# Candidate attention on eight cores: the first chunk's stores on ScalarE's queue, the third chunk's rows ahead of the last candidates' second group, late factors by groups

## The chip, the cores and the metric

The kernel runs as one program on the 8 cores of one Trainium2 chip; each core works on 64 of 512 batches. The time is the device time of the slowest core in microseconds (us). A difference within 0.2% can't be told from no change for this kernel.

## The reference

For each batch there are 64 candidate vectors and 64 clicked vectors of 256 floats, and a mask for each. The reference, cut to what matters:

```python
v_c = W1[:, :d].T @ w2
v_h = W1[:, d:].T @ w2
bias = jnp.dot(w2, b1) + b2[0]
scores = einsum('bcd,d->bc', cand, v_c)[:, :, None] + einsum('bhd,d->bh', clicked, v_h)[:, None, :] + bias
scores = where(mask_hist[:, None, :], scores, finfo.min)
weights = softmax(scores, axis=-1)
weights = where(mask_cand[:, :, None], weights, 0.0)
user_vector = einsum('bch,bhd->bcd', weights, clicked)
```

A candidate's own score is the same over the whole softmax row, so every row of a batch is the same weighted sum of the clicked vectors ("the user"), scaled by a factor of the candidate: the kernel computes the user once per batch and writes 64 scaled copies of it. The candidates are still read in full, since the factor carries the rounding of score plus top.

## The kernel before

The 64 batches of a core are four chunks (0 to 3) of 16 batches, each with two groups of 8 batches; a tile of a chunk is 128 partitions by 8 rows of 256 floats, rows 0 to 3 being group 0 and rows 4 to 7 group 1. Each load or store moves one group of one chunk: 512 KB.

SP issues all loads first, in the order `w1`, clicked 0, clicked 1, candidates 0, clicked 2, candidates 1, clicked 3, candidates 2, candidates 3, and then all eight stores in the order of chunks and groups (line 281), each after a wait for its rows. So the stores of chunk 0 stand behind all loads on SP's queue.

The scores are dot products of each row with `v_h` or `v_c`. VectorE does most of them (lines 398 and 407, one row each); a few rows are multiplied on GpSimd (lines 307 and 313) and summed on ScalarE (lines 650 and 656). `POOLED_CLICKED` and `POOLED_CAND` say which. From the clicked scores VectorE finds the masked scores (L416), the top of each batch (L423, L429, L433, L438) and the exponents (L443); ScalarE takes exponentials (L676, `terms`). VectorE places them as `weights` (L450), TensorE sums the clicked vectors with them into `user_ps` (L606), ScalarE copies that (L680), and TensorE spreads each user over the partitions of its batch into `wide_ps` (L621). TensorE also sums the terms over a batch (L596), VectorE adds these over rows (L457, `add_sums`).

The candidates' factor of a chunk (`factors`, on GpSimd, four small steps L322 to L329 over 8 rows) waits for all candidate scores of the chunk; ScalarE takes the exponential (L684, `c_factor`). VectorE makes the divisor (L463), its inverse (L468), for chunks 2 and 3 also the masked factor (L472) and the scale (L478); for chunks 0 and 1 GpSimd makes the scale (L335, L339). A row of the output is then `wide_ps` times its scale ("taking" a row): ScalarE takes single rows (L692), and for group 0 of chunks 2 and 3 VectorE takes all four rows in one instruction (L486).

The order on each engine is written out by hand, and semaphores tie the engines together. At the end VectorE ran:

```python
cand_dots(LAST, 0, 1)
place_weights(LAST)
cand_dots(LAST, 1, 4)
times_sum(LAST - 1)
keep_factor(LAST - 1)
cand_dots(LAST, 4, 5)
invert(LAST - 1)
cand_dots(LAST, 5, None)
late_scale(LAST - 1)
take_group(LAST - 1, 0)
add_sums(LAST)
```

and after it the divisor, factor, inverse, scale and taking of chunk 3.

Of the kernel before, what the change touches and what calls it, by code (L numbers as in the profile page):

```python
# [20 lines left out]
POOLED_CLICKED = ((0, 1, 4), (0, 1, 4), (0, 1, 4), (0, 1, 4))  # L21
POOLED_CAND = ((0, 1, 4), (0, 4), (0, 4), (0, 4))
VECTOR_TAKES = ((2, 0), (3, 0))
# [6 lines left out]
def candidate_attention_kernel(  # L30
# [43 lines left out]
    with ExitStack() as ctx:  # L74
# [9 lines left out]
        def sem(name):  # L84
            return ctx.enter_context(nc.semaphore(name))
# [137 lines left out]
        users_ready = sem("users_ready")  # L223
        c_dots = sem("c_dots")
        c_topped = sem("c_topped")
        c_returned = sem("c_returned")
# [31 lines left out]
        def _(sp):  # L258
# [16 lines left out]

            for k in range(CHUNKS):
                for g in range(GROUPS):
                    half = slice(g * ROWS, (g + 1) * ROWS)
                    rows_taken, rows = taken(k, g)
                    sp.wait_ge(rows_taken, rows)  # L280
                    sp.dma_start(out_v[k][:, g], out_sb[k][:, half, :]).then_inc(stored, 16)
# [3 lines left out]
        def _(pool):  # L285
# [31 lines left out]
            def factors(k):  # L317
# [11 lines left out]
                nc.gpsimd.tensor_scalar(c_held[k][:], c_lift[k][:], SLACK, 0.0, ALU.min, ALU.max).then_inc(c_ready, 1)  # L329

            def row_scale(k):
                pool.wait_ge(factor_ready, k + 1)
                if k == 0:
                    pool.wait_ge(masks_ready, 2)
                nc.gpsimd.tensor_tensor(c_kept[k][:], c_factor[k][:], keep[:, k * PAIRS:(k + 1) * PAIRS],  # L335
                                        ALU.mult).then_inc(factor_kept, 1)
                pool.wait_ge(factor_kept, k + 1)
                pool.wait_ge(divisor_inverted, k + 1)
                nc.gpsimd.tensor_tensor(scale[k][:], c_kept[k][:], inv_divisor[k], ALU.mult).then_inc(scale_ready, 1)  # L339
# [6 lines left out]
            for k in range(2, CHUNKS):  # L346
# [4 lines left out]
                cand_products(k - 1)  # L351
            factors(LAST - 1)
            cand_products(LAST)
            factors(LAST)

        @block.vector
        def _(dve):
# [46 lines left out]
            def cand_dots(k, lo, hi):  # L404
                for i in own(POOLED_CAND[k])[lo:hi]:
# [3 lines left out]
                        op0=ALU.mult, op1=ALU.add, accum_out=s_c[k][:, i:i + 1])  # L409
                if hi is None:  # L410
                    last.then_inc(c_dots, 1)
# [48 lines left out]
            def times_sum(k):  # L460
                dve.wait_ge(factor_ready, k + 1)
                dve.wait_ge(sums_added, k + 1)
                nc.vector.tensor_tensor(by_group(divisor[k][:]), by_group(c_factor[k][:]), over_rows(batch_sum[k]),  # L463
                                        ALU.mult).then_inc(divisor_ready, 1)

# [4 lines left out]
            def keep_factor(k):  # L470
                dve.wait_ge(factor_ready, k + 1)
                nc.vector.tensor_tensor(c_kept[k][:], c_factor[k][:], keep_ps[:, k * PAIRS:(k + 1) * PAIRS],  # L472
                                        ALU.mult).then_inc(late_factor_kept, 1)

# [50 lines left out]
            for k in range(2, CHUNKS):  # L525
                clicked_dots(k, 0, 1)
                place_weights(k - 1)
                clicked_dots(k, 1, 4)
                add_sums(k - 1)
                clicked_dots(k, 4, None)  # L530
                times_sum(k - 2)
                invert(k - 2)
                cand_dots(k - 1, 0, 1)
                mask_scores(k)
                cand_dots(k - 1, 1, 2)
                top_of_rows(k)
# [8 lines left out]
            place_weights(LAST)  # L545
            cand_dots(LAST, 1, 4)
            times_sum(LAST - 1)
            keep_factor(LAST - 1)
            cand_dots(LAST, 4, 5)
            invert(LAST - 1)  # L550
            cand_dots(LAST, 5, None)
            late_scale(LAST - 1)
            take_group(LAST - 1, 0)
            add_sums(LAST)
            times_sum(LAST)
            keep_factor(LAST)
# [81 lines left out]
        def _(act):  # L638
# [43 lines left out]
            def cand_exponentials(k):  # L682
                act.wait_ge(c_ready, k + 1)
                nc.scalar.activation(c_factor[k][:], c_held[k][:], ACT.Exp, scale=-1.0).then_inc(factor_ready, 1)  # L684

            def take_users(k, lo, hi):
                scale_known, chunks = scaled(k)
                act.wait_ge(scale_known, chunks)
                for i in range(lo, hi):
                    if i in (lo, ROWS):  # L690
                        act.wait_ge(users_ready, GROUPS * k + i // ROWS + 1)  # L691
                    nc.scalar.activation(out_sb[k][:, i, :], wide_of(k, i // ROWS), ACT.Copy,  # L692
                                         scale=scale[k][:, i:i + 1]).then_inc(users_taken, 1)

            for n in range(len(POOLED_CLICKED[1])):
                sum_clicked(1, n)
# [6 lines left out]
            for k in range(2, CHUNKS):  # L703
                sum_clicked(k, 0)
                sum_clicked(k, 1)
                cand_exponentials(k - 2)
                sum_clicked(k, 2)
                keep_users(k - 1)
                for n in range(len(POOLED_CAND[k - 1])):
                    take_users(k - 2, 2 * n, 2 * n + 2)  # L710
                    sum_cand(k - 1, n)
                clicked_exponentials(k)
                if k < LAST:
# [4 lines left out]
            for n in range(len(POOLED_CAND[LAST])):  # L718
                sum_cand(LAST, n)
            keep_users(LAST)  # L720
            take_users(LAST - 1, ROWS, PAIRS - 1)
            cand_exponentials(LAST)
            take_users(LAST - 1, PAIRS - 1, PAIRS)
            take_users(LAST, ROWS, PAIRS)
# [43 lines left out]
```

## Time and profile before

| | |
|---|---|
| median of 3 runs | 46.77 us (46.74 to 46.78) |
| the profiled execution | 46.53 us |
| its span, slowest core (core 5) | 44.7 us; the other cores 43.0 to 44.7 |
| busy in the span | PE 29.4, DVE 27.0, ACT 24.1, POOL 20.6 us |
| DMA | 13.16 MB, 294 GB/s over the span; 8.92 MB read, 4.19 MB written |

The span runs from the first to the last instruction of a core; the profiled execution's time is 1.8 us longer than the span. A busy share is an average over stages with different limits: no engine is busy for more than two thirds of the span, and the rows of a stage say which wait ends last there.

### The profile page before, as it was taken

How to read it: one execution, taken by the hardware profiler on the slowest of the kernel's cores; microseconds unless marked ns; L12 is line 12 of the kernel's file. 1: busy time of each engine (PE TensorE's matmuls, PEld its weight loads, DVE VectorE, ACT ScalarE, POOL GpSimd, SP SyncE). 2: the span in 40 equal slices, each digit the busy share in tenths (PEclk: the TensorE clock that was granted, in tenths of full speed). 3: DMA queues.
4: the chain of work that ended last, by engine and by line, in shares of the span. 5: the costliest groups of instructions: out<-in, count | busy, mean ns of one | idle time of the engine just before them, and what ended most of it. 6: DMA issues, size and time to landing. Idle time of an engine off the chain costs nothing. (4 is left out here: it accounts for less than half of the span.)

```text
span 44.7 us, 771 instructions; the slowest of 8 cores (43.0 to 44.7 us)
## 1 busy us (share of the span) xinstructions
PE 29.4 (66%) x184; PEld 21.8 (49%) x184; DVE 27.0 (60%) x153; ACT 24.1 (54%) x86; POOL 20.6 (46%) x51
## 2 busy tenths in 40 slices
PE   0999299999999297997597004975935969800000
PEld 0997187799999146973495002244603248200000
DVE  2000499948729678993999007629999994780000
ACT  0480002079174287274599943546997999493000
POOL 4830000694855774978382009783907935000000
PEclk9999999999999999999999997555555555555555
DMA  0496969999798999999999999999737547998990
GB/s 0 95 320 219 287 146 282 326 293 330 282 330 315 377 322 344 322 337 366 352 315 326 267 293 425 352 392 403 322 150 297 201 179 315 352 407 348 403 366 7
DMA packets 3798, 13.16 MB, mean 294 GB/s; under 512 B 594, under 2 KB 594, under 8 KB 3794
## 3 DMA queue, kind: packets, MB, share of 16 engines
q1 hardware_dynamic: 3600, 13.11, 84.9%
q14 instruction: 3, 0.02, 0.3%
q10 hardware_dynamic: 194, 0.01, 0.3%
q8 instruction: 1, 0.02, 0.1%
HBM read 8.92 MB, written 4.19 MB: 293 GB/s over the span
## 5 line engine op out<-in xcount | busy, mean ns | idle before, releaser
L307 POOL TENSOR_TENSOR pool_product<-clicked,v_h 128x256 f32<-128x256 f32 x12 | 8.8, 744 | 10.6 <-DMA clicked<-in_clicked_dram 9.9
L692 ACT ACTIVATE out<-wide_ps,scale 128x256 f32<-128x256 f32 x24 | 9.8, 470 | 1.5 <-POOL scale L339 0.9
L398 DVE CUSTOM_DVE_ANT_0 product<-clicked,v_h_ps 128x256 bf16<-128x256 f32 x20 | 7.8, 413 | 4.3 <-DMA clicked<-in_clicked_dram 4.3
L606 PE MATMUL user_ps<-clicked,weights 128*32 128x256 f32 x64 | 6.0, 509 | 5.2 <-DVE weights L450 5.2
L565 PE MATMUL wide_ps<-ones 128*128 128x128 f32 x54 | 8.4, 325 | 1.2 <-POOL ones L286 1.2
L407 DVE CUSTOM_DVE_ANT_0 cand<-cand,v_c_ps 128x256 f32<-128x256 f32 x23 | 9.0, 405 | 0.0
L565 PEld LDWEIGHTS wide_ps<-ones 128*128 128x128 f32 x54 | 7.9, 236 | 1.2 <-POOL ones L286 1.2
L621 PE MATMUL wide_ps<-user,spread_to 128*128 128x256 f32 x16 | 6.4, 540 | 2.3 <-ACT user L680 2.3
L650 ACT ACTIVATE product<-pool_product 128x256 bf16<-128x256 f32 x12 | 5.0, 415 | 4.3 <-POOL pool_product L307 4.3
L313 POOL TENSOR_TENSOR cand<-cand,v_c 128x256 f32<-128x256 f32 x9 | 6.4, 729 | 1.3 <-DMA cand<-in_cand_dram 1.3
L606 PEld LDWEIGHTS user_ps<-clicked,weights 128*32 128x32 f32 x64 | 2.1, 132 | 7.7 <-DVE weights L450 6.3
L621 PEld LDWEIGHTS wide_ps<-user,spread_to 128*128 128x128 f32 x16 | 3.7, 257 | 3.1 <-ACT user L680 2.7
L656 ACT ACTIVATE cand<-cand 128x256 f32<-128x256 f32 x9 | 3.8, 419 | 0.9 <-POOL cand L313 0.8
L627 PEld LDWEIGHTS user_ps<-ones 128*128 128x128 f32 x24 | 3.0, 192 | 0.1
L627 PE MATMUL user_ps<-ones 128*128 128x128 f32 x24 | 3.0, 275 | 0.0
L596 PEld LDWEIGHTS sums_ps<-terms,same_batch 128*128 128x128 f32 x8 | 1.6, 250 | 2.4 <-issue 2.4
L660 ACT ACTIVATE v_h<-v_h_ps 128x256 f32<-128x256 f32 x1 | 0.4, 383 | 4.3 <-PE v_h_ps L572 4.3
L572 PE MATMUL v_h_ps<-w_sb,w_wide 128*128 128x256 f32 x4 | 2.1, 674 | 0.9 <-DVE w_wide L363 0.9
L363 DVE COPY w_wide<-vectors_sb 128x256 f32<-128x256 f32 x1 | 0.3, 294 | 3.9 <-DMA vectors_sb<-in_vectors_dram 3.9
L486 DVE TENSOR_TENSOR out<-wide_ps,scale 128x1024 f32<-128x1024 f32 x2 | 2.4, 1224 | 0.1
L650 ACT ACTIVATION_READ_ACCUMULATOR product<-pool_product 128x1 f32 x12 | 2.3, 188 | 0.0
L643 ACT ACT_TABLE_LOAD x1 | 1.3, 1283 | 1.7 <-PEq L757 1.7
(61 smaller groups left out, 36.8 us busy)
## 6 DMA issues: line engine op xcount, KB each, us to landing
clicked<-in_clicked_dram SPq DMA_DIRECT2D x8, 512.0 KB, 12.0
cand<-in_cand_dram SPq DMA_DIRECT2D x8, 512.0 KB, 18.4
out_dram<-out SPq DMA_DIRECT2D x8, 512.0 KB, 3.6
w_sb<-in_w_dram SPq DMA_DIRECT2D x1, 512.0 KB, 3.7
vectors_sb<-in_vectors_dram ACTq DMA_DIRECT2D x1, 2.0 KB, 4.2
masks_u<-in_masks_dram ACTq DMA_DIRECT2D x1, 8.0 KB, 4.7
bias_terms<-in_b_dram ACTq DMA_DIRECT2D x1, 0.0 KB
```

Source lines behind the costliest of these rows:

```text
L307: nc.gpsimd.tensor_tensor(pool_product[k][:, n, :], clicked_sb[k][:, i, :], v_h[:], ALU.mult).then_inc(h_multiplied, 1)
L313: nc.gpsimd.tensor_tensor(cand_sb[k][:, i, :], cand_sb[k][:, i, :], v_c[:], ALU.mult).then_inc(c_multiplied, 1)
L398: last = nc.vector.tensor_tensor_reduce(out=product[k][:, i, :], in0=clicked_sb[k][:, i, :], in1=v_h_ps, scale=1.0, scalar=0.0, op0=ALU.mu ...
L407: last = nc.vector.tensor_tensor_reduce(out=cand_sb[k][:, i, :], in0=cand_sb[k][:, i, :], in1=v_c_ps, scale=1.0, scalar=0.0, op0=ALU.mult, ...
L486: nc.vector.tensor_tensor(out_sb[k][:, rows, :], wide_of(k, g).unsqueeze(1).to_broadcast(wide), scale[k][:, rows].unsqueeze(2).to_broadcas ...
L565: nc.tensor.matmul(wide_ps[0][:, 0:P], ones[:, 0:P], ones[:, 0:P], start=True, stop=True)
L606: nc.tensor.matmul(user_ps[c * STRIP:(c + 1) * STRIP, 0:D], weights[k][:, i, :], clicked_sb[k][:, i, :], start=(half == 0), stop=(half == ...
L621: nc.tensor.matmul(wide_of(k, g), spread_to[:, g, :], user[k][:], start=True, stop=True).then_inc(users_ready, 1)
L627: nc.tensor.matmul(user_ps[:, 0:P], ones[:, 0:P], ones[:, 0:P], start=True, stop=True)
L650: nc.scalar.activation(product[k][:, i, :], pool_product[k][:, n, :], ACT.Copy, accum_out=s_h[k][:, i:i + 1]).then_inc(h_summed, 1)
L656: nc.scalar.activation(cand_sb[k][:, i, :], cand_sb[k][:, i, :], ACT.Copy, accum_out=s_c[k][:, i:i + 1]).then_inc(c_summed, 1)
L692: nc.scalar.activation(out_sb[k][:, i, :], wide_of(k, i // ROWS), ACT.Copy, scale=scale[k][:, i:i + 1]).then_inc(users_taken, 1)
```

## The change

Five edits, in the words of the code. (1) The two stores of chunk 0 leave SP's list and are issued by ScalarE (`store_first`): group 0's after chunk 1's last pooled candidate sum, group 1's after chunk 3's first pooled clicked sum. (2) In the last stretch VectorE takes group 0 of chunk 2 ahead of rows 4 to 7 of the last candidates. (3) The factors of chunks 2 and 3 are made group by group in three steps each instead of four over the chunk (`late_factors`); the clamp at zero, which was a `max` in the fourth step, becomes a `min` with 1 after the exponential, in the two products that use the factor. (4) In chunk 3 one candidate row (row 4) goes from GpSimd and ScalarE to VectorE. (5) `add_sums` of the chunk before is moved from the middle of the clicked scores to behind the masked scores. Some takings of rows on ScalarE change places.

```diff
-POOLED_CAND = ((0, 1, 4), (0, 4), (0, 4), (0, 4))
+POOLED_CAND = ((0, 1, 4), (0, 4), (0, 4), (0,))
...
-            for k in range(CHUNKS):
+            for k in range(1, CHUNKS):
                 for g in range(GROUPS):
...
+            def late_factors(k, g):
+                pooled = [i for i in POOLED_CAND[k] if i < (g + 1) * ROWS]
+                pool.wait_ge(c_group_dots, GROUPS * VECTOR_SCALES.index(k) + g + 1)
+                pool.wait_ge(c_summed, count(POOLED_CAND, k) + len(pooled))
+                pool.wait_ge(top_kept, k + 1)
...
+                nc.gpsimd.tensor_tensor(c_top[k][:, rows], s_c[k][:, rows], top_rows, ALU.add).then_inc(late_topped, 1)
...
+                nc.gpsimd.tensor_tensor(c_back[k][:, rows], c_top[k][:, rows], s_c[k][:, rows],
+                                        ALU.subtract).then_inc(late_returned, 1)
...
+                nc.gpsimd.tensor_scalar(c_held[k][:, rows], c_back[k][:, rows], top_wide[k][:, g:g + 1], SLACK,
+                                        ALU.subtract, ALU.min).then_inc(late_held, 1)
...
-            factors(LAST - 1)
+            for g in range(GROUPS):
+                late_factors(LAST - 1, g)
             cand_products(LAST)
-            factors(LAST)
+            for g in range(GROUPS):
+                late_factors(LAST, g)
...
-                nc.vector.tensor_tensor(by_group(divisor[k][:]), by_group(c_factor[k][:]), over_rows(batch_sum[k]),
-                                        ALU.mult).then_inc(divisor_ready, 1)
+                nc.vector.scalar_tensor_tensor(out=by_group(divisor[k][:]), in0=by_group(c_factor[k][:]), scalar=1.0,
+                                               in1=over_rows(batch_sum[k]), op0=ALU.min,
+                                               op1=ALU.mult).then_inc(divisor_ready, 1)
...
-                clicked_dots(k, 1, 4)
-                add_sums(k - 1)
-                clicked_dots(k, 4, None)
+                clicked_dots(k, 1, None)
                 times_sum(k - 2)
                 invert(k - 2)
                 cand_dots(k - 1, 0, 1)
                 mask_scores(k)
+                add_sums(k - 1)
...
-            cand_dots(LAST, 1, 4)
+            cand_dots(LAST, 1, 2)
             times_sum(LAST - 1)
             keep_factor(LAST - 1)
-            cand_dots(LAST, 4, 5)
+            cand_dots(LAST, 2, 3)
             invert(LAST - 1)
-            cand_dots(LAST, 5, None)
             late_scale(LAST - 1)
             take_group(LAST - 1, 0)
             add_sums(LAST)
+            cand_dots(LAST, 3, None)
...
+            def store_first(g):
+                rows_taken, rows = taken(0, g)
+                act.wait_ge(rows_taken, rows)
+                act.dma_start(out_v[0][:, g], out_sb[0][:, g * ROWS:(g + 1) * ROWS, :]).then_inc(stored, 16)
...
                 sum_clicked(k, 0)
+                if k == LAST:
+                    store_first(1)
                 sum_clicked(k, 1)
...
+                if k == 2:
+                    store_first(0)
                 clicked_exponentials(k)
...
+            take_users(LAST - 1, ROWS, ROWS + 1)
             keep_users(LAST)
-            take_users(LAST - 1, ROWS, PAIRS - 1)
+            take_users(LAST - 1, ROWS + 1, PAIRS)
             cand_exponentials(LAST)
-            take_users(LAST - 1, PAIRS - 1, PAIRS)
             take_users(LAST, ROWS, PAIRS)
```

On ScalarE, in the middle of the program (sums of chunk 1's candidates, then exponentials of chunk 2, takings of chunk 0, sums of chunk 3's clicked rows), the order before was:

```order
L692 ACTIVATE out0<-wide_ps0,scale0 128x256 x2
L656 ACTIVATE cand1,s_c1<-cand1 128x256
L676 ACTIVATE terms2<-exponent2 128x8
L692 ACTIVATE out0<-wide_ps1,scale0 128x256 x4
L650 ACTIVATE product3,s_h3<-pool_product3 128x256 x2
L684 ACTIVATE c_factor1<-c_held1 128x8
L650 ACTIVATE product3,s_h3<-pool_product3 128x256
```

and is now:

```order
L722 ACTIVATE out0<-wide_ps0,scale0 128x256 x2
L683 ACTIVATE cand1,s_c1<-cand1 128x256
L729 DMA out_0_dram<-out0 128x1024
L703 ACTIVATE terms2<-exponent2 128x8
L722 ACTIVATE out0<-wide_ps1,scale0 128x256 x4
L677 ACTIVATE product3,s_h3<-pool_product3 128x256
L729 DMA out_0_dram<-out0 128x1024
L677 ACTIVATE product3,s_h3<-pool_product3 128x256
L714 ACTIVATE c_factor1<-c_held1 128x8
L677 ACTIVATE product3,s_h3<-pool_product3 128x256
```

The two DMA rows are new, and the exponentials (`terms2`) and the second clicked sum stand one DMA issue later.

On VectorE, from the divisor of chunk 2 to the end of the last candidates (`ISA cand3` is one row's dot product, `ISA s_c3` the reading of its sum), the order before was:

```order
L463 TENSOR_TENSOR divisor2<-c_factor2,v_c_ps 128x8
L472 TENSOR_TENSOR c_kept2<-c_factor2,v_c_ps 128x8
L407 ISA cand3,s_c3<-cand3,v_c_ps 128x256
L407 ISA s_c3 128x1
L468 RECIPROCAL v_c_ps<-divisor2 128x8
L407 ISA cand3,s_c3<-cand3,v_c_ps 128x256
L407 ISA s_c3 128x1
L478 TENSOR_TENSOR scale2<-c_kept2,v_c_ps 128x8
L486 TENSOR_TENSOR out2<-wide_ps0,scale2 128x1024
L457 TENSOR_REDUCE v_c_ps<-sums_ps 128x2
```

and is now:

```order
L488 SCALAR_TENSOR_TENSOR divisor2<-c_factor2,v_c_ps 128x8
L498 SCALAR_TENSOR_TENSOR c_kept2<-c_factor2,v_c_ps 128x8
L430 ISA cand3,s_c3<-cand3,v_c_ps 128x256
L430 ISA s_c3 128x1
L494 RECIPROCAL v_c_ps<-divisor2 128x8
L505 TENSOR_TENSOR scale2<-c_kept2,v_c_ps 128x8
L513 TENSOR_TENSOR out2<-wide_ps0,scale2 128x1024
L482 TENSOR_REDUCE v_c_ps<-sums_ps 128x2
L430 ISA cand3,s_c3<-cand3,v_c_ps 128x256
L430 ISA s_c3 128x1
L430 ISA cand3,s_c3<-cand3,v_c_ps 128x256
L430 ISA s_c3 128x1
```

The taking of `out2` stood behind the last of six rows; now four of seven rows stand behind it.

On GpSimd, from the factors of chunk 2 to the end, the order before was:

```order
L322 TENSOR_TENSOR c_top2<-s_c2,top_wide2 128x8
L324 TENSOR_TENSOR c_back2<-c_top2,s_c2 128x8
L326 TENSOR_TENSOR c_lift2<-c_back2,top_wide2 128x8
L329 TENSOR_SCALAR c_held2<-c_lift2 128x8
L313 TENSOR_TENSOR cand3<-cand3,v_c 128x256 x2
L322 TENSOR_TENSOR c_top3<-s_c3,top_wide3 128x8
L324 TENSOR_TENSOR c_back3<-c_top3,s_c3 128x8
L326 TENSOR_TENSOR c_lift3<-c_back3,top_wide3 128x8
L329 TENSOR_SCALAR c_held3<-c_lift3 128x8
```

and is now:

```order
L344 TENSOR_TENSOR c_top2<-s_c2,top_wide2 128x4
L346 TENSOR_TENSOR c_back2<-c_top2,s_c2 128x4
L349 TENSOR_SCALAR c_held2<-c_back2,top_wide2 128x4
L344 TENSOR_TENSOR c_top2<-s_c2,top_wide2 128x4
L346 TENSOR_TENSOR c_back2<-c_top2,s_c2 128x4
L349 TENSOR_SCALAR c_held2<-c_back2,top_wide2 128x4
L317 TENSOR_TENSOR cand3<-cand3,v_c 128x256
L344 TENSOR_TENSOR c_top3<-s_c3,top_wide3 128x4
L346 TENSOR_TENSOR c_back3<-c_top3,s_c3 128x4
L349 TENSOR_SCALAR c_held3<-c_back3,top_wide3 128x4
L344 TENSOR_TENSOR c_top3<-s_c3,top_wide3 128x4
L346 TENSOR_TENSOR c_back3<-c_top3,s_c3 128x4
L349 TENSOR_SCALAR c_held3<-c_back3,top_wide3 128x4
```

Each chunk's four steps over 8 rows became two times three steps over 4, and the second group's three steps of chunk 3 are the last rows.

## Rows read from the trace of the kernel before

**Rows 1.** Spans of the cores: from first to last instruction, and mean granted clock of TensorE.

```profile
core 1: 44.7 us, clock 0.786
...
core 5: 44.7 us, clock 0.807
```

**Rows 2.** Core 5, busy time by stretch; the last two columns are DMA share and GB/s.

```profile
24.00:28.00 4.00, 0.84 (x11) 0.44 (x13) 1.50 (x10) 2.69 (x10) 1.20 (x2) 0.94 0.97 327
...
33.00:34.00 1.00, 0.00 (x0) 0.00 (x0) 0.96 (x8) 0.99 (x6) 0.30 (x2) 0.50 0.27 111
...
39.00:43.00 4.00, 0.00 (x0) 0.00 (x0) 1.06 (x1) 1.57 (x4) 0.00 (x0) 0.50 0.96 387
```

**Rows 3.** Core 5, timeline of SP's store issues: start, duration (us).

```profile
24.22 0.35 SPq L281 DMA_DIRECT2D out_dram<-out  x1
...
40.08 0.92 SPq L281 DMA_DIRECT2D out_dram<-out  x2
```

**Rows 4.** Core 5, line 281 (all eight stores): from issue to landing.

```profile
DMA to landing us min/median/max: 2.9/3.6/9.3
```

**Rows 5.** Core 5, line 281, the two issues of 40.0 to 41.0 us.

```profile
DMA to landing us min/median/max: 3.1/3.4/3.7
```

**Rows 6.** Core 1, line 281, the two issues of 39.0 to 40.1 us.

```profile
L281 SPq DMA_DIRECT2D out_dram<-out x2: 332/332/332, 39.4 to 40.0; - x2
...
DMA to landing us min/median/max: 3.7/4.0/4.3
```

**Rows 7.** Core 5, line 267, the issues of 10.96 to 12.5 us: both halves of `cand3`.

```profile
L267 SPq DMA_DIRECT2D cand<-in_cand_dram x2: 672/857/1042, 11.0 to 12.1; - x2
...
DMA to landing us min/median/max: 21.3/21.4/21.5
```

**Rows 8.** Core 5, timeline, a DMA issue on ScalarE's queue.

```profile
1.26 0.44 ACTq L640 DMA_DIRECT2D masks_u<-in_masks_dram  x1
```

**Rows 9.** The page's DMA issues: KB each, us from issue to landing.

```profile
masks_u<-in_masks_dram ACTq DMA_DIRECT2D x1, 8.0 KB, 4.7
```

**Rows 10.** Core 5, line 262, the three issues of 1.2 to 2.2 us.

```profile
L262 SPq DMA_DIRECT2D clicked<-in_clicked_dram x3: 422/423/429, 1.2 to 2.2; - x3
...
DMA to landing us min/median/max: 6.8/8.1/9.1
```

**Rows 11.** Core 5, timeline of VectorE: start, duration, line; idle time before in brackets.

```profile
29.94 0.17 DVE L457 TENSOR_REDUCE v_c_ps<-sums_ps 128x2 f32<-128x8 f32 x1 [1.17 <-PE sums_ps L596]
...
30.96 0.23 DVE L416 SCALAR_TENSOR_TENSOR v_c_ps<-s_h,bias_sb,v_c_ps 128x8 f32<-128x8 f32 x1
...
33.39 0.41 DVE L407 CUSTOM_DVE_ANT_0 cand<-cand,v_c_ps 128x256 f32<-128x256 f32 x1
...
35.90 0.16 DVE L478 TENSOR_TENSOR scale<-c_kept,v_c_ps 128x8 f32<-128x8 f32 x1
...
36.10 1.23 DVE L486 TENSOR_TENSOR out<-wide_ps,scale 128x1024 f32<-128x1024 f32 x1
...
37.24 0.17 DVE L457 TENSOR_REDUCE v_c_ps<-sums_ps 128x2 f32<-128x8 f32 x1
...
38.12 0.16 DVE L463 TENSOR_TENSOR divisor<-c_factor,v_c_ps 128x8 f32<-128x8 f32 x1 [0.72 <-ACT c_factor L684]
```

**Rows 12.** Core 5, timeline of GpSimd.

```profile
37.37 0.20 POOL L326 TENSOR_TENSOR c_lift<-c_back,top_wide 128x8 f32<-128x8 f32 x1
...
37.65 0.19 POOL L329 TENSOR_SCALAR c_held<-c_lift 128x8 f32<-128x8 f32 x1
```

**Rows 13.** Core 5, timeline of ScalarE.

```profile
24.37 0.21 ACT L656 ACTIVATION_READ_ACCUMULATOR cand<-cand 128x1 f32 x1
...
27.88 0.19 ACT L650 ACTIVATION_READ_ACCUMULATOR product<-pool_product 128x1 f32 x1
...
30.24 0.19 ACT L650 ACTIVATION_READ_ACCUMULATOR product<-pool_product 128x1 f32 x1
...
36.39 0.19 ACT L656 ACTIVATION_READ_ACCUMULATOR cand<-cand 128x1 f32 x1
```

More of the change, by code:

```diff
@@ L224, in candidate_attention_kernel @@
         c_dots = sem("c_dots")
+        c_group_dots = sem("c_group_dots")
+        late_topped = sem("late_topped")
+        late_returned = sem("late_returned")
+        late_held = sem("late_held")
         c_topped = sem("c_topped")
@@ L329, in factors @@
                 nc.gpsimd.tensor_scalar(c_held[k][:], c_lift[k][:], SLACK, 0.0, ALU.min, ALU.max).then_inc(c_ready, 1)
+            def late_factors(k, g):
[3 more added lines that the diff above has]
+                pool.wait_ge(top_kept, k + 1)
+                n = GROUPS * VECTOR_SCALES.index(k) + g + 1
+                rows = slice(g * ROWS, (g + 1) * ROWS)
+                top_rows = top_wide[k][:, g:g + 1].to_broadcast([P, ROWS])
+                nc.gpsimd.tensor_tensor(c_top[k][:, rows], s_c[k][:, rows], top_rows, ALU.add).then_inc(late_topped, 1)
+                pool.wait_ge(late_topped, n)
+                nc.gpsimd.tensor_tensor(c_back[k][:, rows], c_top[k][:, rows], s_c[k][:, rows],
+                                        ALU.subtract).then_inc(late_returned, 1)
+                pool.wait_ge(late_returned, n)
+                nc.gpsimd.tensor_scalar(c_held[k][:, rows], c_back[k][:, rows], top_wide[k][:, g:g + 1], SLACK,
+                                        ALU.subtract, ALU.min).then_inc(late_held, 1)
             def row_scale(k):
@@ L409, in cand_dots @@
                         op0=ALU.mult, op1=ALU.add, accum_out=s_c[k][:, i:i + 1])
-                if hi is None:
+                    if k in VECTOR_SCALES and i in (own(POOLED_CAND[k])[-1], [n for n in own(POOLED_CAND[k]) if n < ROWS][-1]):
+                        last.then_inc(c_group_dots, 1)
+                if hi is None and k not in VECTOR_SCALES:
                     last.then_inc(c_dots, 1)
@@ L471, in keep_factor @@
                 dve.wait_ge(factor_ready, k + 1)
[L472 to L473 removed]
+                nc.vector.scalar_tensor_tensor(out=c_kept[k][:], in0=c_factor[k][:], scalar=1.0,
+                                               in1=keep_ps[:, k * PAIRS:(k + 1) * PAIRS], op0=ALU.min,
+                                               op1=ALU.mult).then_inc(late_factor_kept, 1)
             def late_scale(k):
@@ L682, in cand_exponentials @@
             def cand_exponentials(k):
-                act.wait_ge(c_ready, k + 1)
+                if k in VECTOR_SCALES:
+                    act.wait_ge(late_held, GROUPS * (VECTOR_SCALES.index(k) + 1))
+                else:
+                    act.wait_ge(c_ready, k + 1)
                 nc.scalar.activation(c_factor[k][:], c_held[k][:], ACT.Exp, scale=-1.0).then_inc(factor_ready, 1)
```

## The prediction, made before the changed kernel ran

> **What bounds the kernel now.** I first read the spans: cores 1 and 5 end last, both at 44.7 us [rows 1]; the profiled execution took 46.53 us, so about 1.8 us lie outside the span and I take them as unchanged. All sums below are for core 5 in that execution.
>
> Next the end of the span, read from SP's store issues and their landings. The last two stores are issued together, at 40.08 and some 0.6 us later [rows 3], and land 3.1 and 3.7 us after their issues [rows 5]: at 43.2 and 44.4, and the span ends 0.3 us later. A store that has the DMA engines to itself lands in 2.9 us, the least of the eight [rows 4]. In the last stretch stores move 387 GB/s [rows 2], so the 0.524 MB of one store take 1.35 us of that 2.9, and data begin to move about 1.55 us after the issue. So the end is: issue of chunk 3's first store, 2.9 us, 1.2 us for the second store behind it (43.2 to 44.4), 0.3 us. That is 4.4 us from issue to end with an empty queue. Core 5 needed 44.7 - 40.08 = 4.6, so hardly 0.2 us of its end is a backlog of earlier stores. Core 1 needed more: its pair was issued at 39.4 and 40.0 and landed 3.7 and 4.3 us later [rows 6], so 44.7 - 39.4 = 5.3, of which 0.9 us is backlog.
>
> What sets the issue at 40.08 is seen in VectorE's timeline [rows 11]. It starts the last candidates' rows at 33.39, does the six rows by 35.90, then the scale, the taking of chunk 2's group 0 at 36.10 (1.23 us), the sums at 37.24, and is idle for 0.72 us until the divisor of chunk 3 at 38.12, which waits for ScalarE's exponential. From the divisor to the store are 40.08 - 38.12 = 1.96 us. The exponential hangs on GpSimd's four factor steps, and these on the last pooled sum on ScalarE, over at 36.39 + 0.19 = 36.58 [rows 13].
>
> Last the loads. The DMA engines are never idle while loads run: 0.97 of the time at 327 GB/s between 24 and 28 us; afterwards there are holes, 0.27 between 33 and 34 [rows 2]. The two halves of the last candidates are issued at 11.0 and 12.1 us and land 21.3 and 21.5 us later, at 32.3 and 33.6 [rows 7]. So VectorE's start on them at 33.39 comes only 1.1 us after the first half has landed. Chunk 0's stores, issued from 24.22 on, stand behind these loads on the same queue: the largest landing time of a store is 9.3 us [rows 3, 4].
>
> **The change, part by part.** Call S the start of the last candidates on VectorE.
>
> *From S to the store of chunk 3's group 0.* Before: 40.08 - 33.39 = 6.69 us. Now, in the new order: the six rows with what stands between them, 35.90 - 33.39 = 2.51; the seventh row that GpSimd gives away, 0.41; scale, taking and sums, which now stand ahead of the second group's rows, 36.10 - 35.90 = 0.20 and 37.24 - 36.10 = 1.14 and about 0.09 [rows 11]. Before, the factor loop through GpSimd and ScalarE ran beside the taking, from 36.58 to 38.12 = 1.54 us, and only 0.72 of it was seen as idle time. Now the last row's dot product comes after the taking, so nothing is left on VectorE to cover the loop, and it is paid in full: 1.54 less one GpSimd step, 37.65 - 37.37 = 0.28 [rows 12], so 1.26. Then 1.96 to the store. The sum is 2.51 + 0.41 + 1.43 + 1.26 + 1.96 = 7.57. The products that now clamp are three-operand instructions; the nearest of that form took 0.23 [rows 11] where the divisor took 0.16, so 0.07 for each of the two before the last scale: 7.7 us, or 1.0 us more than before. The taking of group 0 of chunk 2 ends some 1.1 us earlier, counted from S, which removes backlog that core 5 hardly has.
>
> *When S comes.* `add_sums` behind the masked scores removes VectorE's wait of 1.17 us on TensorE's sums [rows 11]. But the masked scores need ScalarE's sum of chunk 3's last pooled clicked row, over at 30.24 + 0.19 = 30.43 [rows 13], and stood at 30.96 [rows 11]: at most 0.5 us comes through. With undelayed loads S could be 33.39 - 0.5 = 32.9, and never before the landing at 32.3.
>
> *What the stores do to the loads.* Before, they cost the loads nothing. Now group 0's is issued right after chunk 1's last pooled sum, 24.37 + 0.21 = 24.6, and group 1's after chunk 3's first, about 28.1 [rows 13]; with the 1.55 us of start their data move from about 26.2 and 29.7, both before the landing at 32.3. The trace of before has no large store beside loads. Two bounds: nothing, if the stores only fill time that loads lose; and 2 x 1.35 = 2.7 us, if every byte of a store pushes a load back. Nearest is this: the mask load, on ScalarE's queue, was issued at 1.26 and landed after 4.7 us, while the quickest of the loads issued by SP at 1.2 to 2.2 took 6.8 us [rows 8 to 10]; so a transfer on ScalarE's queue does not wait for what SP's queue holds, it takes turns with it. For turns, the price is near the upper bound. Something comes off: loads run at 327 where stores reach 387 GB/s, so (387 - 327) / 387 = 15% of the engines' time is lost to waiting and may be filled, 0.9 us of the 6.1 us from 26.2 to 32.3. I take 2.7 - 0.9 = 1.8 us.
>
> On this the Trainium skill (DMA: Bandwidth & Descriptors, section Queues, rings and completion order) says that ScalarE and SP each own one ring on the same 16 engines, and that an engine goes round between its rings packet by packet; the mask load agrees with that. By the rule alone the whole 2.7 us would count, and the time would be 0.9 us above my forecast.
>
> So the landing is at 32.3 + 1.8 = 34.1, and S = 34.1: VectorE, ready at 32.9, now waits about 1.2 us there. The second half lands at 33.6 plus at most 2.7 = 36.3, and is needed at S + 2.9 = 37.0, behind the taking: its delay is covered, unless S comes earlier than that.
>
> *What is hidden.* Each DMA issue holds ScalarE for 0.44 us [rows 8]. The first delays the exponentials of chunk 2, but VectorE waits for clicked 3 there anyway; the second delays clicked sums that wait for loads. Without that cover each would cost up to 0.4 us. Three factor steps instead of four for chunk 2 and one pooled row less relieve GpSimd and ScalarE, neither of which ends last there now.
>
> **The sum.** S 34.1 + 7.7 = 41.8 for the store's issue, + 4.4 = 46.2 for the end of the span, 1.5 us after 44.7. On the median of 46.77 (0.24 above the profiled execution) that is 48.3 us.
>
> **Rivals.**
> *The stores fill only lost time.* Loads are late by 0 to 0.8 us; S = 32.9 to 33.1. End 32.9 + 7.7 + 4.4 = 45.0, or 47.1 us with 0.3 to 0.5 us lost to the longer chain alone. For it: the 15% of lost engine time; against it: the engines' share of 0.97.
>
> *Faster: the backlog was the bound.* With chunk 0's stores gone from SP's queue and chunk 2's group 0 stored earlier, the last pair meets empty engines in each core. Where the backlog is 0.9 us, as in core 1, the tail gives back nearly all of the 1.0 us of the chain, and the earlier S comes on top: 0.4 to 0.5 us less than before, 46.3 us. It decides if S comes at 44.7 - 4.4 - 7.7 = 32.6 or earlier in core 5, that is if loads are late by less than 0.3 us and VectorE gains more than I let through. Against it: that landing cannot be before 32.3, and every byte of delay is seen.
>
> *No change.* The two cancel, at a delay of some 0.5 us with all of the backlog gone in the core that ends last: 46.8 us.
>
> *All of the delay.* 2.7 us late and nothing filled: S = 35.0, end 47.1, 49.2 us.
>
> **How the numbers follow.** A difference within 0.2% (0.1 us) can't be told from no change. Late loads (47.6 to 49.2, the last rival in it): 0.62, and its middle is the forecast of 48.3. Stores filling lost time: 0.19 (46.9 to 47.6). No change: 0.06. Faster: 0.13. So slower 0.81, same 0.06, faster 0.13. The range reaches from 46.5, inside the faster case, to 49.3, which takes in the upper bound of the delay.
>
> **What the changed kernel's profile would show.** VectorE idle ahead of the first dot product of `cand3`, released by the candidates' DMA; the second half's landing near 35.5; idle time of about 1.3 us ahead of the last divisor, released by ScalarE's exponential; last pair of stores issued near 41.8 and 42.3, landing 2.9 and about 3.6 us later. Chunk 0's stores should land some 4 us after their issue instead of 8 to 9. I am wrong if the candidates land when they did before, if VectorE does not wait for them, or if cores with a backlog of 0.9 us were the rule and set the end.

## The result, and the profile after

The changed kernel took 47.52 us (median; 46.99 to 48.82) beside 46.78 us for the kernel before on the same chip. Its ratio to before is 1.017, 95% interval 1.010 to 1.023; run again on another chip the same kernel gave 1.011 (1.002 to 1.019). So the change makes the kernel slower, by some 0.5 to 0.8 us, a third to a half of the 1.5 us that was forecast. Ratios here leave out disturbed executions (one die longer at a lower clock, or over 1.5% above the fastest of the kernel); two profiles below fell in one, and that with the stores back on SP is read whole, since its dies agree (44.4 and 44.2 us), that with the stores issued late mostly in core 1, which ends like most others.

The profiled execution took 47.41 us, and core 6 ends last. Its span:

```profile
core 6: 45.4 us, clock 0.830
```

[rows 1] had 44.7 us for the slowest cores, so the span has grown by 0.7 us. VectorE's timeline of core 6 (start, duration; in brackets the idle time ahead and what ended it) answers to [rows 11]:

```profile
32.03 0.17 DVE L468 TENSOR_TENSOR exponent<-v_c_ps,top_wide 128x8 f32<-128x8 f32 x1
33.19 0.42 DVE L430 CUSTOM_DVE_ANT_0 cand<-cand,v_c_ps 128x256 f32<-128x256 f32 x1 [0.99 <-DMA cand<-in_cand_dram]
...
34.22 0.41 DVE L430 CUSTOM_DVE_ANT_0 cand<-cand,v_c_ps 128x256 f32<-128x256 f32 x1
...
34.56 0.21 DVE L494 RECIPROCAL v_c_ps<-divisor 128x8 f32<-128x8 f32 x1
34.87 0.16 DVE L505 TENSOR_TENSOR scale<-c_kept,v_c_ps 128x8 f32<-128x8 f32 x1
35.07 1.22 DVE L513 TENSOR_TENSOR out<-wide_ps,scale 128x1024 f32<-128x1024 f32 x1
36.37 0.17 DVE L482 TENSOR_REDUCE v_c_ps<-sums_ps 128x2 f32<-128x8 f32 x1
36.45 0.41 DVE L430 CUSTOM_DVE_ANT_0 cand<-cand,v_c_ps 128x256 f32<-128x256 f32 x1
...
37.47 0.42 DVE L430 CUSTOM_DVE_ANT_0 cand<-cand,v_c_ps 128x256 f32<-128x256 f32 x1
...
39.13 0.16 DVE L488 SCALAR_TENSOR_TENSOR divisor<-c_factor,v_c_ps 128x8 f32<-128x8 f32 x1 [1.24 <-ACT c_factor L714]
39.21 0.15 DVE L498 SCALAR_TENSOR_TENSOR c_kept<-c_factor,v_c_ps 128x8 f32<-128x8 f32 x1
```

Two idle times stand out: 0.99 us ahead of the first dot product of the last candidates, ended by their load, where [rows 11] have none, and 1.24 us ahead of the last divisor, ended by ScalarE's exponential (0.72 before). Between them hardly anything waits: at 36.45 the second group's rows follow the sums at once, so the second half of the candidates, though late, is there in time. What the 1.24 us consists of is seen on GpSimd, which begins the last factor steps only after the last dot product:

```profile
37.98 0.20 POOL L344 TENSOR_TENSOR c_top<-s_c,top_wide 128x4 f32<-128x4 f32 x1 [2.38 <-DVE s_c L430]
...
38.56 0.30 POOL L349 TENSOR_SCALAR c_held<-c_back,top_wide 128x4 f32<-128x4 f32 x1
```

The end of the program, core 6: SP's last two issues, and their landings (us after the issue).

```profile
41.09 0.81 SPq L285 DMA_DIRECT2D out_dram<-out  x2
```

```profile
DMA to landing us min/median/max: 3.0/3.3/3.6
```

Core 6 needs 45.4 - 41.09 = 4.3 us from the issue to the end, against 4.6 in core 5 and 5.3 in core 1 before [rows 1, 3, 6]. Its stretch of 42 to 44 us moves 403 GB/s at a DMA share of 1.00 ([rows 2]: 387 at 0.96).

Chunk 0's stores, on ScalarE's queue, core 6: issues, then landings, then what each DMA queue moved in four stretches (packets, MB, share of 16 engines; q1 is SP's queue, q10 ScalarE's).

```profile
L729 ACTq DMA_DIRECT2D out_dram<-out x2: 362/364/367, 25.1 to 27.6; - x2
...
DMA to landing us min/median/max: 6.9/7.4/7.9
```

```profile
q1 hardware_dynamic: 202, 0.73, 99.8%
...
q1 hardware_dynamic: 124, 0.46, 105.6%
...
q1 hardware_dynamic: 77, 0.27, 63.1%
q10 hardware_dynamic: 19, 0.08, 15.7%
...
q10 hardware_dynamic: 126, 0.48, 58.6%
q1 hardware_dynamic: 101, 0.36, 44.6%
```

The first group is 25.1 to 27.5 us, the second 27.5 to 28.8, the third 28.8 to 30.0, the fourth 30 to 32. The first store is issued at 25.12, and until 28.8 its queue moves nothing: 3.7 us (3.7 to 4.2 in the eight cores), where 1.55 had been reckoned with. The two stores land 6.9 to 7.9 us after their issues here and 6.5 to 8.3 over the eight cores, where some 4 had been forecast. From 30 us on it takes turns with the loads, and moves more than they do. The halves of `cand3` in the same core answer to [rows 7]:

```profile
L271 SPq DMA_DIRECT2D cand<-in_cand_dram x2: 656/1089/1522, 11.4 to 13.0; - x2
...
DMA to landing us min/median/max: 21.7/22.1/22.5
```

One core is not enough here, since before the cores ended last for different reasons: some began the last candidates late, some had a backlog of stores. This table has the mean over the eight cores of one execution of each kernel, and of a second one for two of them, worked out from the timelines and landings of all cores (us; "end" is the span; "take first" is edit 2 and stands for the taking of chunk 2's group 0 ahead of the second group's rows; S is VectorE's start on the last candidates, "issue" that of chunk 3's first store, "tail" from there to the end of the span).

| kernel | half 1 of `cand3` lands | half 2 | VectorE ready | S | S to issue | tail | end, mean | end, slowest |
|---|---|---|---|---|---|---|---|---|
| before | 31.52 | 32.85 | 32.10 | 32.05 | 6.64 | 5.28 | 43.97 | 44.74 |
| changed | 32.35 | 34.58 | 31.58 | 32.37 | 7.91 | 4.41 | 44.68 | 45.42 |
| changed, again | 32.11 | 34.34 | 31.67 | 32.37 | 7.97 | 4.43 | 44.78 | 45.15 |
| changed, stores on SP | 31.71 | 32.96 | 31.74 | 31.88 | 8.01 | 4.42 | 44.31 | 44.98 |
| before, stores on ScalarE | 32.00 | 34.28 | 32.29 | 32.61 | 7.03 | 5.01 | 44.65 | 45.01 |
| changed, without take first | 32.52 | 34.78 | 32.01 | 32.61 | 6.96 | 5.13 | 44.70 | 45.42 |
| changed, without both | 31.38 | 32.65 | 31.39 | 31.52 | 6.73 | 5.22 | 43.47 | 43.98 |
| changed, without both, again | 31.84 | 33.13 | 31.63 | 31.90 | 6.66 | 5.32 | 43.88 | 44.36 |
| before, sums moved | 31.39 | 32.64 | 31.43 | 31.45 | 6.41 | 5.75 | 43.62 | 44.24 |
| changed, row 4 given back | 32.11 | 34.50 | 31.40 | 32.16 | 7.63 | 4.41 | 44.20 | 44.42 |
| changed, without both, row 4 given back | 31.49 | 32.72 | 31.37 | 31.55 | 6.49 | 5.62 | 43.66 | 44.36 |

From before to the changed kernel the mean core gets S 0.32 us later, 1.27 us more from S to the store's issue, and a tail 0.87 us shorter: 0.72 us in all, as much as the slowest core (0.68). Two executions of one kernel differ by 0.1 and 0.4 us in the mean end, the 0.4 all in S, while chain and tail agree within 0.1 us; so a small difference of S between two rows says little by itself.

### The profile page after: what moved, and what is told of

Same layout as the page of the kernel before. It is cut to its first block, busy times and chain, and to the rows that moved or that the text cites. A ratio compares the mean times of both kernels' runs of the same rounds, so it can differ in the third digit from the quotient of the medians.

```text
span 45.4 us, 776 instructions; the slowest of 8 cores (43.8 to 45.4 us)
## 1 busy us (share of the span) xinstructions
PE 28.0 (62%) x184; PEld 21.1 (47%) x184; DVE 27.7 (61%) x155; ACT 23.3 (51%) x84; POOL 21.2 (47%) x54
## 4 chain that ended last, share of the span: by engine, by line
DMA 48%; SPq 22%; PE 5%; DVE 5%; issue 4%; ACT 3%; POOL 1%; POOLq 1%; ACTq 1%; DVEq 0%
DMA cand<-in_cand_dram 48%; SPq L271 11%; SPq L266 10%; PE user_ps L633 4%; ACT out L722 3%; DVE cand L430 2%; PE sums_ps L623 1%; SPq L273 1%; POOLq L74 1%; ACTq L74 1%; ACT c_factor L714 0%; DVE weights L475 0%; POOL c_top L344 0%; DVE s_c L430 0%; POOL c_back L346 0%
## 5 line engine op out<-in xcount | busy, mean ns | idle before, releaser
L633 PE MATMUL user_ps<-clicked,weights 128*32 128x256 f32 x64 | 5.1, 447 | 2.8 <-DVE weights L475 2.8
L317 POOL TENSOR_TENSOR cand<-cand,v_c 128x256 f32<-128x256 f32 x8 | 5.7, 731 | 2.2 <-DMA cand<-in_cand_dram 2.1
L599 PEld LDWEIGHTS v_h_ps<-w_sb,w_wide 128*128 128x128 f32 x4 | 1.2, 323 | 4.2 <-DVE w_wide L386 4.1
```

The costliest lines, as they stand in the source:

```text
L317: nc.gpsimd.tensor_tensor(cand_sb[k][:, i, :], cand_sb[k][:, i, :], v_c[:], ALU.mult).then_inc(c_multiplied, 1)
L633: nc.tensor.matmul(user_ps[c * STRIP:(c + 1) * STRIP, 0:D], weights[k][:, i, :], clicked_sb[k][:, i, :], start=(half == 0), stop=(half == ...
```

## The experiments

Theories: (A) the stores on ScalarE's queue delay the last candidates and so S; (B) the taking ahead lays the factor loop bare and makes the chain longer. Rival: the tail gives back all of B, and only A costs. The first four kernels undo A, B or both, or do A alone; all ran beside the kernel before.

**Stores back on SP, all else changed.**

```diff
-            for k in range(1, CHUNKS):
+            for k in range(CHUNKS):
...
-                    store_first(1)
...
-                    store_first(0)
```

> The changed kernel with chunk 0's stores back behind the loads on SP's queue; all its other edits stay. Theory (order): of the 0.7 us by which the mean core ends later, the new order from the last candidates' start S to the store of chunk 3's group 0 costs 1.27 us, the stores beside the loads delay S by about 0.8 us, and the emptier queue at the end gives back 0.9. Without the stores beside the loads S comes at about 31.6 instead of 32.4, S to issue stays at 7.9, issue to end 4.4 to 4.6: 0.6 us below the changed kernel, 46.8 to 47.0 us, level with the kernel before. Rival 1 (stores alone): the stores are the whole loss and the order gains: below the kernel before, about 46.3. Rival 2 (backlog): without the early stores the last pair waits for the queue again, issue to end 5.3 as before: no gain over the changed kernel, 47.5.

Measured: 1.007 (0.993 to 1.021), too wide to say. It was therefore run again:

> The changed kernel with chunk 0's stores back on SP, a second time, since the first interval of its ratio (0.993 to 1.021) held every theory. Theory (order): S near 31.6 to 32.0, S to issue 7.9 to 8.2, issue to end 4.4; 0 to 0.8% above the kernel before. Rival 1 (stores alone): 0.5 to 1% below it. Rival 2 (backlog): 1.2% or more above, issue to end 5.3.

Measured: 0.998 (0.992 to 1.004), 46.75 us beside 46.99, which is a little below what was expected. VectorE in core 7, its slowest:

```profile
32.56 0.41 DVE L430 CUSTOM_DVE_ANT_0 cand<-cand,v_c_ps 128x256 f32<-128x256 f32 x1
...
38.67 0.16 DVE L488 SCALAR_TENSOR_TENSOR divisor<-c_factor,v_c_ps 128x8 f32<-128x8 f32 x1 [1.24 <-ACT c_factor L714]
```

The wait for the candidates is gone and the 1.24 us at the divisor stay, so the two belong to different edits. The tail is 4.42 us in the mean, as in the changed kernel: its short tail comes from the taking ahead, not from the stores' other queue. Edits 2 to 5 together cost nothing that can be told.

**The stores on ScalarE alone.**

```diff
-            for k in range(CHUNKS):
+            for k in range(1, CHUNKS):
...
                 sum_clicked(k, 0)
+                if k == LAST:
+                    store_first(1)
...
+                if k == 2:
+                    store_first(0)
                 clicked_exponentials(k)
```

> The kernel before with only chunk 0's stores on ScalarE's queue. Theory (order): S 0.3 to 0.5 us later, S to issue 6.7 to 7.3 (the second half of the last candidates lands near 34.6 and is needed 1.4 us after S), issue to end down from 5.3 to 4.6 to 5.0: 46.8 to 47.2 us, 0 to 1% above the kernel before. Rival 1 (stores alone): the whole loss, 47.5. Rival 2 (backlog): the emptier queue at the end pays, 46.2.

Measured: 1.006 (1.001 to 1.010), and run again:

> The kernel before with only chunk 0's stores on ScalarE's queue, a second time, for an undisturbed profile. Theory (order): S 0.2 to 0.5 us later, S to issue 6.7 to 7.2 with idle time of VectorE ahead of the second group's rows, issue to end about 5.0; 0.3 to 0.9% above the kernel before. Rival (stores alone): 1.5% above.

Measured: 1.008 (1.001 to 1.016). VectorE in core 0, its slowest:

```profile
33.10 0.42 DVE L407 CUSTOM_DVE_ANT_0 cand<-cand,v_c_ps 128x256 f32<-128x256 f32 x1 [0.74 <-DMA cand<-in_cand_dram]
...
35.25 0.42 DVE L407 CUSTOM_DVE_ANT_0 cand<-cand,v_c_ps 128x256 f32<-128x256 f32 x1 [0.84 <-DMA cand<-in_cand_dram]
```

Here VectorE waits twice, for the first half and, with no taking in between, for the second half too. The chain from S grows by 0.39 us in the mean (7.03 against 6.64) though no instruction of it was changed.

**The changed kernel without the taking ahead.**

```diff
+            cand_dots(LAST, 3, None)
             take_group(LAST - 1, 0)
             add_sums(LAST)
-            cand_dots(LAST, 3, None)
```

> The changed kernel with VectorE's taking of chunk 2's group 0 put behind the second group of the last candidates again, so that the factor loop of chunk 3 runs beside it; stores on ScalarE's queue stay. Theory (order): S to issue falls from 7.9 to about 7.0 (6.4 and some 0.6 of waiting for the second half of the last candidates, which is no longer covered), issue to end 4.4 to 4.9: 46.7 to 47.1 us, 0.4 to 0.8 below the changed kernel. Rival 1 (stores alone): the order does not matter, 47.5. Rival 2 (backlog): the later store of chunk 2 brings the queue back, issue to end 5.3, and no more than 0.2 us is gained.

Measured: 1.009 (1.003 to 1.015). VectorE in core 7:

```profile
33.08 0.42 DVE L430 CUSTOM_DVE_ANT_0 cand<-cand,v_c_ps 128x256 f32<-128x256 f32 x1 [0.31 <-DMA cand<-in_cand_dram]
...
35.62 0.42 DVE L430 CUSTOM_DVE_ANT_0 cand<-cand,v_c_ps 128x256 f32<-128x256 f32 x1 [0.69 <-DMA cand<-in_cand_dram]
...
36.99 1.22 DVE L513 TENSOR_TENSOR out<-wide_ps,scale 128x1024 f32<-128x1024 f32 x1
...
38.39 0.16 DVE L488 SCALAR_TENSOR_TENSOR divisor<-c_factor,v_c_ps 128x8 f32<-128x8 f32 x1
```

The divisor no longer waits, since the taking at 36.99 covers the loop: theory B's mechanism is shown. But the second half's delay comes out from under its cover, 0.69 us, and the tail is long again (5.13, where 4.4 to 4.9 had been expected). So while the stores are on ScalarE, undoing the taking ahead gains little: in time the second rival comes nearer than the theory.

**Both undone.**

```diff
-            for k in range(1, CHUNKS):
+            for k in range(CHUNKS):
...
+            cand_dots(LAST, 3, None)
             take_group(LAST - 1, 0)
             add_sums(LAST)
-            cand_dots(LAST, 3, None)
```

> Both undone: stores of chunk 0 on SP, the taking behind all rows; what stays are the moved sums, the factors by groups and the row given to VectorE. Theory (order): S near 31.6, S to issue near 6.4, the store of chunk 3's group 0 is issued near 38.0 instead of 38.7 before, but eight stores behind loads that end at 32.9 take until 43.6 at 1.35 us each, so most of it turns into backlog: issue to end 5.6 to 5.9, 46.4 to 46.8 us, 0 to 0.8% below the kernel before. Rival (no limit by the queue): the whole 0.7 us is gained, 46.0.

> Stores on SP and taking behind all rows, a second time, to confirm that it is faster than both kernels: 0.3 to 1.2% below the kernel before. If the first interval was luck: within 0.3%.

Measured: 0.992 (0.986 to 0.998), and again 0.987 (0.976 to 0.998): faster than both kernels. With the stores on SP the taking ahead costs 1.1 to 1.5% (0.992 beside 1.007 on one chip, 0.987 beside 0.998 on another; the intervals of each pair overlap, but the table has much the same: from S to the end 8.01 + 4.42 = 12.43 us with it, 6.73 + 5.22 = 11.95 and 6.66 + 5.32 = 11.98 without). Where the stores are on ScalarE it costs hardly anything (1.009 without it, 1.011 and 1.017 with it). With the taking behind, the stores' queue costs 1.009 - 0.992 = 1.7% (the same chip), 0.8 us. With and without these stores on ScalarE the table has four pairs of kernels, and in each S comes later with them, by 0.5 to 0.9 us. So theory A costs in either order, theory B only where the stores are on SP, and the two do not add up. The rival falls where the stores are on SP, since 0.45 us of B stay. Where they are on ScalarE it is not excluded: 7.91 + 4.41 = 12.32 us with the taking ahead, 6.96 + 5.13 = 12.09 without, and the same end.

**The unaltered change once more, beside the next three kernels.**

> The changed kernel again, unaltered, beside the kernel before on the chip of this set. Both theories: 1.0 to 2.3% above the kernel before.

Measured: 1.011 (1.002 to 1.019).

**The sums moved, alone.**

```diff
-                clicked_dots(k, 1, 4)
-                add_sums(k - 1)
-                clicked_dots(k, 4, None)
+                clicked_dots(k, 1, None)
...
                 mask_scores(k)
+                add_sums(k - 1)
```

> The kernel before with only the sums of a chunk's terms moved behind the masked scores. Theory (the wait on TensorE's sums is removed and half a microsecond comes through to the start S of the last candidates, but the store queue at the end takes most of it back): S some 0.4 us earlier than before where the loads let it, S to issue 6.6, issue to end longer than before's 5.3 by most of it; 46.4 to 46.8 us, 0 to 0.8% below before. Rival (the end follows VectorE): the whole 0.5 us, 46.3 us, 1.1% below. Rival (no effect): S and time unchanged.

Measured: 0.999 (0.995 to 1.004). VectorE's start comes earlier as it should (31.45 against 32.05 in the mean) and the chain is 0.23 us shorter, but the tail takes back 0.47 of this 0.83 (5.75 against 5.28): an earlier start meets a longer backlog of stores on SP's queue. The rest shows in the profiled execution (46.07 against 46.53 us), but over all executions no gain can be told.

**The stores on ScalarE, but behind its exponentials of the last chunk** (and without the taking ahead).

```diff
-                if k == LAST:
-                    store_first(1)
...
-                if k == 2:
+                clicked_exponentials(k)
+                if k == LAST:
                     store_first(0)
-                clicked_exponentials(k)
+                    store_first(1)
```

> The changed kernel with the taking behind all rows, and with both stores of chunk 0 still on ScalarE's queue but issued late, after the exponentials of the last chunk (near 32 us), when nearly all loads have landed. Theory (stores beside loads take turns with them, and start late because the engines still hold loads): the last candidates land as without the stores, near 31.5 and 32.8; the stores land 3 to 5 us after their issue instead of 7 to 8; S near 31.6, S to issue 6.4 to 6.9; the engines lose up to 1 us of work between the end of the loads and the first store, so the end is 0 to 0.8 us above that of the kernel with these stores on SP: 46.4 to 47.2 us. Rival (ScalarE's queue itself is slow): the stores land 6.5 us or more after their issue here too, and the end is that much later.

Measured: 1.027 (1.021 to 1.033), well above what was expected. Core 1: line 729, then ScalarE and VectorE.

```profile
L729 ACTq DMA_DIRECT2D out_dram<-out x2: 372/520/668, 31.2 to 31.6; - x2
...
DMA to landing us min/median/max: 4.1/4.5/5.0
```

```profile
32.35 0.84 ACT L722 ACTIVATE out<-wide_ps,scale 128x256 f32<-128x256 f32 x2 [0.98 <-issue]
33.08 0.21 ACT L714 ACTIVATE c_factor<-c_held 128x8 f32<-128x8 f32 x1
```

```profile
33.32 0.16 DVE L488 SCALAR_TENSOR_TENSOR divisor<-c_factor,v_c_ps 128x8 f32<-128x8 f32 x1 [1.29 <-ACT c_factor L714]
```

The two issues hold ScalarE for 0.98 us, the factor of chunk 2 stands behind them, and VectorE waits 1.29 us for it (1.03 to 1.40 in the eight cores). The last candidates land as without these stores, at 31.04 and 32.26 in the mean, but the chain from S to the issue is 7.86 us, against 6.73 and 6.66 with the stores on SP. So the loss is a new wait, not a dear transfer. It does not explain the whole 2.7%: the mean core ends at 44.4 us, 0.5 to 0.9 later than with the stores on SP, and why the slowest ends at 45.5 us or later in every execution was not followed up. The same stores, on the same queue, issued 6 us later, land in 4.1 to 5.0 us instead of 6.9 to 7.9 (over the eight cores 4.0 to 5.6 instead of 6.5 to 8.3).

**Row 4 given back to GpSimd and ScalarE, all else changed.**

```diff
-POOLED_CAND = ((0, 1, 4), (0, 4), (0, 4), (0,))
+POOLED_CAND = ((0, 1, 4), (0, 4), (0, 4), (0, 4))
```

> The changed kernel with row 4 of the last candidates given back to GpSimd and ScalarE. Theory (with nothing beside it, each row's dot product behind the taking stands on the path): S to issue falls from 7.9 by one row, 0.34, to 7.55; time 0.3 us below the changed kernel, 0.5 to 1.5% above before. Rival (the pooled row comes last): the second half lands near 34.6, GpSimd and ScalarE need 1.3 us more for it, but VectorE's last row ends near 36.3, so nothing is lost by it; if it were, S to issue would stay at 7.9 or more.

Measured: 1.004 (0.997 to 1.010). The chain from S is 7.63 us, 0.34 less than in the unaltered change beside it. VectorE in core 0:

```profile
36.44 0.42 DVE L430 CUSTOM_DVE_ANT_0 cand<-cand,v_c_ps 128x256 f32<-128x256 f32 x1
...
38.14 0.16 DVE L488 SCALAR_TENSOR_TENSOR divisor<-c_factor,v_c_ps 128x8 f32<-128x8 f32 x1 [1.28 <-ACT c_factor L714]
```

The loop costs the same behind an earlier last dot product, so the row is paid in full where nothing covers the loop.

**Both undone, and row 4 given back** (the diffs of both above): only the moved sums, the factors by groups and the order of ScalarE's takings are left of the change.

> The same with row 4 of the last candidates back on GpSimd and ScalarE, so that of the change only the moved sums and the factors by groups are left. Theory (the queue at the end is what is left): VectorE ends up to 0.3 us earlier or, since the pooled row then comes last, at the same time, and issue to end grows by what is gained: the same time as the kernel with row 4 on VectorE, within 0.4%. Rival (VectorE's order still sets the end): 0.3 us faster, 1.2 to 1.5% below the kernel before.

Measured: 0.986 (0.977 to 0.995), 46.22 us beside 46.99, the same as with row 4 on VectorE (0.987). VectorE's last divisor and the last two stores in core 5, the slowest:

```profile
36.59 0.16 DVE L488 SCALAR_TENSOR_TENSOR divisor<-c_factor,v_c_ps 128x8 f32<-128x8 f32 x1 [0.28 <-ACT c_factor L714]
```

```profile
L285 SPq DMA_DIRECT2D out_dram<-out x2: 332/332/333, 38.6 to 39.2; - x2
...
DMA to landing us min/median/max: 4.0/4.4/4.8
```

The issue comes earlier (38.04 in the mean against 38.25 and 38.55), and the tail is longer by 0.3 to 0.4 us. In core 5 the DMA engines are full from 38 to 42 us (share 1.02, 408 GB/s), so the last pair stands there behind earlier stores; but from 36 to 38 us they are at 0.66, short of stores to move. So the stores' bytes hold the end, and the chain still decides when they come. In the mean the last load lands at 32.72 and the last store at 43.27, 10.55 us later (before 43.58 - 32.85 = 10.73); that is as long as eight stores at 1.32 us would take, but only 3.4 of their 4.2 MB move in it, so a bound by these bytes alone is not shown. Which of the remaining edits brings the 1% is not settled: this kernel's interval and that of the sums alone (0.995 to 1.004) touch, and the profiled executions agree (46.15 and 46.07 us).

## Why the prediction was right in direction and too high in size

**The term that failed** is "I take 2.7 - 0.9 = 1.8 us" for the delay of the last candidates, and in it the step "data begin to move about 1.55 us after the issue". The first half landed 0.83 us later in the mean of the changed kernel; over the five executions with these stores on ScalarE early and the six without in the table it is 32.22 against 31.56, 0.66 us. The second half is late by 1.67 us (34.50 against 32.83). So the price for all of the stores' bytes was nearly right, 1.7 us, and so was the part that fills lost time (about 1.0 of 2.7); but it falls on the second half. The 1.55 us was a store's least landing time less the time of its bytes, and so held what comes behind the last byte too. With the engines to themselves data begin sooner: the first packets of the last pair came 0.78 to 0.83 us after the issue in the eight cores. In core 6, issued at 41.09, nothing moves from 41.1 to 41.9 us, and the first store's 0.52 MB from 41.9 to 43.2; it lands at 44.1:

```profile
q1 hardware_dynamic: 128, 0.52, 99.6%
```

Beside loads the data began after 3.7 us, so that most of the stores' bytes moved between 30 and 34 us (0.96 of 1.05 MB in core 6), and by 30 us SP's queue had moved 8.46 of the loads' 8.91 MB, where those up to the end of the first half have 8.39. That the late start is why the first half is delayed less than the second is argued from these bytes; no run changes the start alone. With 0.83 in place of 1.8 the sum for core 5 gives a landing at 33.1, behind VectorE's 32.9; S = 33.1, and 33.1 + 7.9 + 4.4 = 45.4 us, the end of the slowest core now. That it agrees is luck in part: the slowest is now core 6, and core 5, with S at 32.19, ended at 44.5.

The Trainium skill (DMA: Bandwidth & Descriptors, section Latency and other measured facts) has about 0.6 us to the first byte of a transfer that SP or ScalarE issues. With the engines to themselves 0.78 to 0.83 us comes near it; beside loads the packets of a store began 3.7 us after the issue, and the measurement decides. The turns that the Trainium skill describes (DMA: Bandwidth & Descriptors, section Queues, rings and completion order) are in the rows once both queues have packets: 58.6% and 44.6% of the engines' time from 30 to 32 us.

**The second half** was said to be covered by the taking "unless S comes earlier". It was late by 1.7 us and nothing waited for it; where the taking is not ahead of it, it costs 0.69 to 0.84 us in the slowest cores and makes the chain 0.2 to 0.4 longer in the mean.

**The chain from S to the store**, forecast 7.7, is 7.91, and 7.90 or 7.91 in each of the eight cores. Its parts in core 6: to the end of the last dot product 37.89 - 33.19 = 4.70 (forecast 2.51 + 0.41 + 1.43 = 4.35); the bare loop 39.13 - 37.89 = 1.24 (1.26); to the issue 41.09 - 39.13 = 1.96 (1.96). The missing 0.35 is two steps. The inverse and the scale, 34.56 to 35.07, take 0.51 with no dot product beside them, of which 0.31 had been counted (0.20, and in the 2.51 the 0.11 ahead of the last row); before, that row stood between them and hid the rest. And the sums begin 36.37 - 35.07 = 1.30 us after the taking where 1.14 had been counted: so early they wait for TensorE's sums, over at 36.34.

```profile
35.74 0.60 PE L623 MATMUL sums_ps<-terms,same_batch 128*128 128x8 f32 x2
```

The 0.14 for the clamping products was not to be paid: they took 0.16 and 0.15 us.

**VectorE ready**, "at most 0.5 us comes through": 31.58 against 32.10, 0.52. The two issues on ScalarE, forecast as hidden, set nothing there: once ready, VectorE waits another 0.5 to 1.2 us for the load in each of the eight cores.

**The tail**: 4.41 us in the mean, forecast 4.4. But what it is compared with was read from core 5, whose 4.66 was the least of the eight before; the mean was 5.28. I had named "cores with a backlog of 0.9 us were the rule and set the end" as what would make me wrong. They were the rule, and each lost it. They did not set the end alone: core 5 ended last with an S 1.3 us above the mean and hardly a backlog. That is why neither the 1.27 us of the chain nor the rival's gain appears whole. In the changed kernel core 5 met the condition of the faster rival (S at 32.19, where 32.6 or earlier was asked) and ended 0.3 us sooner than before; but core 6, with S at 33.19, now sets the end.

In time the result lies at the upper edge of the case where the stores fill only lost time (47.1 us, 46.9 to 47.6). Its mechanism did not come about, since the second half paid 1.7 us.

## What to carry to other kernels

When a transfer is moved to a second queue, ask which load's last bytes it meets at the time that its own data start, and measure that start from packets and beside traffic: a landing time less the time of the bytes is not it. The load that is late may be the next one. An instruction that covers a round trip through other engines is not free to be moved ahead: price the whole round trip (here 1.24 us where 0.72 had been seen) and the small steps that lose their cover with it. Compare all cores before choosing the one to sum: with two limits close together, the core that ends last shows one of them.

## What the runs showed of the hardware that was not expected

- A 512 KB store issued beside running loads had its first packets 3.7 us after its issue, and two such landed after 6.9 to 7.9 us (core 6); issued when the loads were nearly in, after 4.1 to 5.0 (core 1 of that run). With the engines to themselves the first packets came after 0.83 us and the first of the last pair landed after 3.0 (core 6). Why the start beside loads is late was not settled.
- Loads and stores together moved more than loads with hardly a store beside them, and little more than stores alone (403 GB/s, above): core 6 of the changed kernel, by stretch (last two columns: DMA share, GB/s).

```profile
28.00:30.00 2.00, 0.16 (x1) 0.17 (x2) 1.64 (x11) 1.58 (x7) 1.83 (x6) 1.00 0.97 330
30.00:32.00 2.00, 1.81 (x4) 0.91 (x4) 2.00 (x14) 2.00 (x8) 1.21 (x5) 0.50 1.03 420
```

- Two DMA issues one behind the other on ScalarE held it for 0.98 us (0.37 the one, 0.67 the other), beside 0.36 for a single one.
- On GpSimd the step with an operand from memory in place of a constant took 0.30 us for 128x4; the two steps that it stands for took 0.20 and 0.19 for 128x8 [rows 12].
